# Products that nobody reads, put into TensorE's waits at nine places of a four-layer gated network

**Profiler page.** How to read it: one execution, slowest core, us unless ns; L and a number is a source line. 1 busy time by engine, 2 the same in 40 slices (tenths; PEclk the granted TensorE clock), 3 DMA queues, 4 the chain that set the end, 5 groups by cost and what they waited for, 6 DMA issues and landing times.

```text
span 703.9 us, 9911 instructions
## 1 busy us (share of the span) xinstructions
PE 607.5 (86%) x3313; PEld 440.0 (63%) x3313; DVE 503.8 (72%) x880; ACT 333.2 (47%) x524; POOL 296.9 (42%) x258
## 2 busy tenths in 40 slices
PE   5988988998789999999999999995798756599776
PEld 3556765554468888888888888873455422477453
DVE  6997767898575665657575656659789689954795
ACT  3763354777532433333343343332576438433683
POOL 4001323233434656656666656642234237410163
PEclk9998999999899999999999999997999879699996
DMA  8810003400206343333334333002000000000001
GB/s 285 296 71 30 1 1 129 198 1 1 91 0 202 112 145 125 134 127 104 127 122 148 118 127 104 30 1 89 1 1 2 0 2 0 1 1 0 1 15 46
DMA packets 26791, 52.62 MB, mean 75 GB/s; under 512 B 3218, under 2 KB 15588, under 8 KB 26372
## 3 DMA queue, kind: packets, MB, share of 16 engines
q1 hardware_dynamic: 26756, 52.17, 21.7%
HBM read 49.40 MB, written 2.76 MB: 74 GB/s over the span
## 4 chain that ended last, share of the span: by engine, by line
PE 51%; DVE 13%; ACT 6%; issue 2%; POOL 2%; DVEq 0%; ACTq 0%; POOLq 0%
PE ps L1955 25%; PE ps L1964 13%; PE ps L1859 2%; PE ps L2061 1%; PE ps L1721 1%; PE ps L2071 1%; DVE EX L1334 1%; DVE MX L1331 1%; ACT EX L932 1%; DVE T L1661 1%; PE ps L2090 1%; PE ps L2102 1%; PE ps L2139 1%; PE ps L2078 1%; POOL X L624 1%
## 5 line engine op out<-in xcount | busy, mean ns | idle before, releaser
L710 POOL TENSOR_TENSOR HE<-HE,CE 128x512 f32<-128x512 f32 x64 | 103.6, 1619 | 103.3 <-DVE HE L1447 96.8
L956 ACT ACTIVATE SGE<-ps 128x512 f32<-128x512 f32 x68 | 40.7, 598 | 159.0 <-PE ps L1955 159.0
L1447 DVE TENSOR_TENSOR HE<-SGE,ps 128x512 f32<-128x512 f32 x68 | 46.4, 682 | 86.4 <-ACT SGE L956 86.3
L1955 PE MATMUL ps<-LH,WH 128*128 128x512 f32 x272 | 84.4, 391 | 0.0
L1955 PE MATMUL ps<-LL,WH 128*128 128x512 f32 x272 | 84.1, 390 | 0.0
L1955 PE MATMUL ps<-LH,WL 128*128 128x512 f32 x272 | 83.7, 389 | 0.0
L1453 DVE TENSOR_TENSOR HLE<-HE,HHE 128x512 fp32r<-128x512 f32 x64 | 51.3, 801 | 15.3 <-ACT HHE L963 15.3
L1955 PEld LDWEIGHTS ps<-LL,WH 128*128 128x128 f32 x272 | 51.3, 189 | 10.8
L1955 PEld LDWEIGHTS ps<-LH,WH 128*128 128x128 f32 x272 | 51.3, 189 | 10.7
L1955 PEld LDWEIGHTS ps<-LH,WL 128*128 128x128 f32 x272 | 51.2, 188 | 10.7
L713 POOL TENSOR_TENSOR WL<-RAWE,WH 128x768 fp32r<-128x768 f32 x30 | 56.9, 1896 | 0.0
(11 more groups left out here) (317 smaller groups left out, 1299.8 us busy)
## 6 DMA issues: line engine op xcount, KB each, us to landing
CE<-comb SPq DMA_DIRECT2D x32, 512.0 KB, 3.9
RAWE<-in_moe SPq DMA_DIRECT2D x34, 384.0 KB, 4.3
W2F<-in_w SPq DMA_DIRECT2D x1, 3072.0 KB, 13.2
W2S<-in_w SPq DMA_DIRECT2D x8, 384.0 KB, 4.4
RAWGU<-in_wgu SPq DMA_DIRECT2D x1, 1408.0 KB, 6.4
X<-in_x SPq DMA_DIRECT2D x2, 512.0 KB, 4.0
CTXT<-in_ctxT SPq DMA_DIRECT2D x1, 1024.0 KB, 5.0
CTX<-in_ctx SPq DMA_DIRECT2D x1, 1024.0 KB, 8.2
```

Of the source, the lines that this page charges most:

```text
L710: nc.gpsimd.tensor_tensor(HE[:, g], HE[:, g], CE[:, slot, g * NB:(g + 1) * NB], ALU.mult).then_inc(ce_done, 1)
L956: nc.scalar.activation(SGE[:, q], ps[:, 2 * q, :], ACT.Silu).then_inc(silu_done, 1)
L1447: nc.vector.tensor_tensor(HE[:, q], SGE[:, q], ps[:, 2 * q + 1, :], ALU.mult).then_inc(up_done, 1)
L1955: last = nc.tensor.matmul(ps[:, 2 * q + m, :], w[:, slot, (2 * m + k) * P:(2 * m + k + 1) * P], x[:, k, g * NB:(g + 1) * NB], start=n == 0 ...
```

**Timings so far.**

| what | us |
|---|---|
| median of 3 runs (703.14 to 706.47) | 705.27 |
| the profiled execution, its own time | 705.7 |
| its span in the profile | 703.9 |
| TensorE (PE) busy | 607.5 |
| VectorE (DVE) busy | 503.8 |
| ScalarE (ACT) busy | 333.2 |
| GpSimd (POOL) busy | 296.9 |

**Computes.**

```python
x = x + tanh(g_xattn[0]) * wkv(time_decay, time_first, layernorm(x), ctx)       # a scan over 128 steps
x = x + tanh(g_ffn[0])   * qlinear_ffn(layernorm(x))                            # integer weights, silu(gate) * up, 704 wide
x = x + tanh(g_xattn[1]) * causal_attention(layernorm(x), ctx, ctx)             # 16 heads of 16
x = x + tanh(g_ffn[1])   * moe(layernorm(x))                                    # softmax router, 3 of 8 groups, 6 of 32 experts, one shared
x = x + tanh(g_xattn[2]) * cross_attention(layernorm(x), ctx)                   # q and out projection on rounded int8 values
x = x + tanh(g_ffn[2])   * bit_ffn(layernorm(x))                                # int8 activations, ternary weights, rms norm, 1024 wide
x = x + tanh(g_xattn[3]) * attention(layernorm(x), ctx + own keys, ctx + own values)
x = x + tanh(g_ffn[3])   * qdq_ffn(layernorm(x))                                # int8 on both sides, 704 wide
def _qdq(x):
    s = jnp.maximum(jnp.max(jnp.abs(x), axis=-1, keepdims=True) / 127.0, 1e-08)
    return jnp.clip(jnp.round(x / s), -127.0, 127.0) * s
```

**Change tried.** A function waits for a count of a semaphore and then issues products of an identity with a constant bf16 tile, 512 columns each, into a bank of PSUM that holds nothing that is still to be read. The program of TensorE calls it at nine places, each time ahead of a wait that was there before; the counts are those of steps that come ahead of the awaited one. The other engines' programs are unchanged.

```diff
--- before.py
+++ after.py
@@ -1708,6 +1708,12 @@
 
         @block.tensor
         def _(pe):
+            def keep_busy(bank, producer, count, n=2):
+
+                pe.wait_ge(producer, count)
+                for _ in range(n):
+                    nc.tensor.matmul(ps[:, bank, :], IDENTB[:], CAUSAL[:].rearrange("p a t -> p (a t)"), start=True, stop=True)
+
             def transpose_ln(n, pairs=range(PAIRS), bank=0, source=ln_ready, count=None):
 
                 count = B * n if count is None else count
@@ -1761,6 +1767,10 @@
                 if b % 2:
                     last.then_inc(fold_psum, 1)
             pe.wait_ge(fold_evac, KC * 2)
+            for n in range(2):
+                keep_busy(5, wkv_guess, 2 * n + 2)
+            for n in range(3):
+                keep_busy(5, yT_ready, n + 1)
             for b in range(B):
                 pe.wait_ge(yT_ready, 2 * (KC - 1) + b // PAIRS + 1)
                 if b >= 2:
@@ -1836,6 +1846,10 @@
             pe.wait_ge(wround_ready, 4 + NT3 + 2)
             transpose_weights(GU_GROUPS, GU_GROUPS + 2, 0)
             pe.wait_ge(wT_ready, GU_GROUPS)
+            keep_busy(2, f0_h, 2 * NH0 - 1)
+            keep_busy(2, f0_hi, 2 * NH0 - 1)
+            keep_busy(2, f0_h, 2 * NH0)
+            keep_busy(2, f0_lo, 2 * NH0 - 1, 1)
             down_l0(1)
             transpose_weights(GU_GROUPS + 2, len(WGROUPS), 0)
             pe.wait_ge(wamax_ready, 3)
@@ -1885,6 +1899,8 @@
                         transpose_ln(2, SECOND_HALF, 6)
                     if s == 0 and a == 1:
                         transpose_q(SECOND_HALF)
+                        keep_busy(7, at_keys, 16 * a + 2)
+                        keep_busy(7, at_shift, 16 * a + 1)
                     if s == 2 * B:
 
                         pe.wait_ge(at_exp, 16 * a + s)
@@ -1926,7 +1942,11 @@
 
 
             pe.wait_ge(gw_lo, 1)
+            keep_busy(6, at_out, 2 * B)
             pe.wait_ge(x_new, 3 * B)
+            keep_busy(6, moments_ready, 4 * B - 1)
+            keep_busy(6, moments_ready, 4 * B)
+            keep_busy(6, rstd_ready, 2 * 3 + 2)
             passes = [(x, w, k) for x, w in ((LH, GWH), (LL, GWH), (LH, GWL)) for k in range(KC)]
             transpose_ln(3)
             for g in range(2):
@@ -2007,6 +2027,14 @@
                 last.then_inc(moe_back, 1)
 
 
+            for b in range(B - 2, B):
+                keep_busy(7, x_new, 3 * B + b + 1)
+            keep_busy(7, moments_ready, 5 * B - 1)
+            keep_busy(7, moments_ready, 5 * B)
+            keep_busy(7, rstd_ready, 2 * 4 + 1)
+            for b in range(PAIRS):
+                keep_busy(7, ln_ready, 4 * B + b + 1)
+            keep_busy(7, rounded, 1)
             for b in range(B):
                 if b == PAIRS:
                     transpose_q(FIRST_HALF)
@@ -2045,6 +2073,13 @@
                 last.then_inc(proj_psum, 1)
 
 
+            for b in range(2, B):
+                keep_busy(6, x_new, 4 * B + b + 1)
+            keep_busy(6, moments_ready, 6 * B)
+            keep_busy(6, rstd_ready, 2 * 5 + 1)
+            for b in range(PAIRS):
+                keep_busy(6, ln_ready, 5 * B + b + 1)
+            keep_busy(6, rounded, B + 1)
             transpose_ln(5, FIRST_HALF, 4, rounded, B)
             pe.wait_ge(w2_tern, 3 * B)
             pe.wait_ge(x_new, 5 * B)
@@ -2061,6 +2096,11 @@
                             last = nc.tensor.matmul(ps[:, 2 * j + m, :], QT[:, k, b * P:(b + 1) * P],
                                                     WT2[:, m, k * HID2 + j * NB:k * HID2 + (j + 1) * NB], start=k == 0, stop=k == KC - 1)
                     last.then_inc(f2_psum, 1)
+            for b in range(B - 3, B):
+                keep_busy(6, f2_h, 2 * b + 2)
+                keep_busy(6, f2_amax, b - 1)
+            for b in range(B - 2, B):
+                keep_busy(6, f2_weighted, b + 1)
             for b in range(B + 1):
                 if b < B:
                     pe.wait_ge(f2_rounded, b + 1)
@@ -2140,6 +2180,10 @@
                     last.then_inc(s3_out, 1)
 
 
+            for b in range(B - 2, B):
+                keep_busy(0, x_new, 6 * B + b + 1)
+            for b in range(2):
+                keep_busy(0, rounded, 2 * B + b + 1)
             transpose_ln(7, FIRST_HALF, 2, rounded, 2 * B)
             for b in range(B + 3):
                 if b < B:
@@ -2156,6 +2200,11 @@
                         last.then_inc(done, 1)
                 if b == 1:
                     transpose_ln(7, SECOND_HALF, 6, rounded, 2 * B)
+                if b == B:
+                    keep_busy(0, f3_gate_scaled, B)
+                    keep_busy(2, f3_up_scaled, B)
+                if b == B + 1:
+                    keep_busy(0, f3_h, B)
                 if b >= 3:
                     h = b - 3
                     pe.wait_ge(f3_hT, 2 * (h + 1))
@@ -2170,6 +2219,8 @@
                     last.then_inc(f3_down, 1)
                 if 2 <= b < B + 2:
                     h = b - 2
+                    if h == B - 1:
+                        keep_busy(2, f3_scales, B)
                     pe.wait_ge(f3_rounded, h + 1)
                     if h == 0:
                         pe.wait_ge(x_new, 7 * B)
```

**Predicted.** TensorE was taken to wait for chains on VectorE, ScalarE and GpSimd, then run at half clock. Of 15 us, 10 kept, 1.5 lost to late pairs, part going to VectorE's next wait: 8 net, 697 us, range 690 to 704.

**Outcome.** Run time stayed within half a per cent, down by 0.32%.

The changed kernel takes 703.38 us (median of 20 runs, 700.74 to 705.90), the kernel before 706.39 us beside it (20 runs, 701.60 to 707.90): 3.0 us less, ratio 0.9968 with a 95% interval of 0.9954 to 0.9982. The ratios here are not the quotients of the two medians (0.9957 in this case); the two differ by up to about 1 us of gain. The profiled execution took 704.3 us, and its span is 702.3 us.

A forecast was written before the change was run, and what follows sets the result against it.

The forecast's parts named there:

- 15 us of work at half clock on the path: Over all places, TensorE's first work behind waits runs at half clock; holding every gap would win some 15 us.
- the clock kept in two thirds of it: Over all gaps, the added products were expected to keep the clock in about two thirds, winning 10 us.
- 1.5 us lost to pairs that start late: Over all places, some 1.5 us expected lost to pairs of products that start just before the awaited step.
- these pieces lie on the chain that ended last: TensorE's half-clock transposes and router products behind idle gaps were claimed to lie on the last-ending chain; no separate size.
- 2 + 2 + 1.8 + 1.5 = 7.3: Estimated wins: WKV and first fold 2 us, router with transposes 2, layer 2's gate 1.8, layer 3's gate and up 1.5.
- 2.4, 2.4 and 1 us: Estimated wins: start of second attention 2.4 us, four pieces at the end 2.4, last down products of layer 0 1.
- 2 us won there: Router with its transposes: 0.9 + 1.2 = 2 us to be won, its twelve products taking 3.88 us against 2.72.
- 1.8 us that the forecast had: Layer 2's gate: 0.9 + 0.9 = 1.8 us to be won if the gap is held.
- 2 us forecast: WKV and first fold: 2 us to be won if the gap is held.
- 1.5 us forecast: Layer 3's gate and up: 1.5 us to be won if the gap is held.
- 1.6 us forecast: Layer 2's transposes: 1.6 us to be won; sixteen took 3.65 us where two times 1.04 would do.
- Pairs as a danger: In nine places, too few columns let the clock fall; each pair delays awaited work about 1 us, giving about 710 us.

**Why the prediction was too high.**

The forecast was 697 us: 15 us of work at half clock on the path, the clock kept in two thirds of it, 1.5 us lost to pairs that start late, 8 us net. Measured were 703.38 us against 706.39 us, 3.0 us. The direction was right, the size was not. The step that failed is "these pieces lie on the chain that ended last". At four of the nine places it did not hold, or what TensorE gained was lost at once: the first fold, the router, layer 2's gate and layer 3's gate. The sum had put 2 + 2 + 1.8 + 1.5 = 7.3 of its 15 us there, before its discount. With products at these four alone the kernel took 707.54 us against 706.52 us (ratio 1.0013, 0.9996 to 1.0031), no gain; with products at the other five alone 699.85 us, 6.7 us less than before.

**The main cause of the 3.0 us: the clock was held behind waits whose next work ends the chain.** With the added waits and no products the kernel took 706.86 us against 706.52 us, so it is the products that win. The products from layer 2's queries to the start of the second attention, and those at the end, put alone into the kernel before, gave 702.31 us against 706.20 us (ratio 0.9959, 0.9935 to 0.9983), as much as all nine places. VectorE runs the same instructions in the same order in every kernel, so what a place wins shows in how much earlier its later instructions start. In all five kernels that have these products, profiled once each, that is 1.5 us at the first and 2.2 us at the second place; at layer 0's last down products it is 1.5 us, in five of five as well. The forecast had 2.4, 2.4 and 1 us there: the end was right, the second attention's start was sized too high, layer 0's products too low. That the first two places alone carry the change's gain is not shown: the changed kernel without their products still took 703.05 us, 3.2 us less than before.

**The main cause of the shortfall, as far as it is shown: the router's pairs stood ahead of work that was ready.** The forecast counted 2 us won there. The twelve products did run at the full clock, but the added waits on the second half's layer norm came ahead of the first half's transposes, which had run 3 us earlier in that gap. With those pairs moved behind the first half's transposes the kernel took 700.90 us (ratio 0.9918, 0.9896 to 0.9940), 2.5 us better than the change and half of the 5 us that were missing; without them 702.48 us. The forecast's term for lost time, 1.5 us, thought only of a pair's length and not of what is queued behind its wait. Over the router itself VectorE falls 1.1 us behind with the pairs as placed and 0.1 with the order mended. Not all of the 1.0 us need be the order: two of three profiles without any product there fall 0.7 and 0.9 us behind too.

**Where the pieces were not on the chain.** The profile of the kernel before could have told part of it. Its chain that ended last goes back to 182.78 us and no further, so it shows nothing of the first fold at 50 us. At layer 3's gate TensorE's first eight transposes, at half clock (662.04 us, 1.92 us long), are not in it; it runs over VectorE, GpSimd and then ScalarE (start us, us, what):

```profile
664.88 2.08 ACT LN L1065 x4
666.97 1.28 ACT L1110
...
669.06 1.61 ACT LN L1071 x4
```

At layer 2's gate the transposes are in that chain, and TensorE won what the forecast said: eight fell from 1.97 to 1.04 us. But VectorE had the second half's layer norm still to do before it could use the result. VectorE's timeline of the kernel before (start us, us, instructions):

```profile
571.26 1.14 DVE L1176 TENSOR_SCALAR LN<-LN,INV 128x256 f32<-128x256 f32 x4
...
577.11 0.23 DVE L1564 TENSOR_SCALAR USC<-DEQ,NWC 128x4 f32<-128x4 f32 x1
577.86 1.41 DVE L1597 SCALAR_TENSOR_TENSOR H<-ps,USC,S 128x512 f32<-128x512 f32 x2 [0.52 <-ACT S L1034]
```

and of the changed kernel:

```profile
572.23 1.14 DVE L1176 TENSOR_SCALAR LN<-LN,INV 128x256 f32<-128x256 f32 x4
...
578.08 0.23 DVE L1564 TENSOR_SCALAR USC<-DEQ,NWC 128x4 f32<-128x4 f32 x1
578.34 1.41 DVE L1597 SCALAR_TENSOR_TENSOR H<-ps,USC,S 128x512 f32<-128x512 f32 x2
```

From L1176 to L1597 it takes 6.60 us before and 6.11 us after: 0.5 us arrives, the idle 0.52 us ahead of L1597, of the 1.8 us that the forecast had. VectorE was the next limit, at once.

At the first fold (2 us forecast) VectorE comes 0.3 to 0.4 us later in all five profiles that have products there. In three of the five the granted clock was full from 49 to 60 us, where it was 0.69 before, and still nothing was won. The last pair waits for the very count that the real work waits for, not for a step ahead of it, and so stands in front of that work: the fold's first transposes start at 49.88 us in the changed kernel, at 49.52 us before. VectorE's timeline at the fold, in the changed kernel:

```profile
48.69 1.29 DVE L1237 SCALAR_TENSOR_TENSOR KP<-AA,BB 128x512 f32<-128x512 f32 x2
50.39 0.88 DVE L1242 SCALAR_TENSOR_TENSOR X<-ps,TG,X 128x256 f32<-128x256 f32 x2 [0.40 <-PE ps L1779]
```

Before, the second of these starts at 50.06 us, with the first at 48.69 us as here. Three of the four profiles without products there fall 0.2 to 0.3 us behind a few instructions later, so the pair costs 0.4 us at most. At layer 3's gate (1.5 us forecast) the last pair waits for the awaited count too; the 0.2 us that VectorE is late behind it are gone by 671 us.

**"The clock is kept in two thirds of the gaps" was about right and still misled.** Time at half clock fell from 79 to 41 us in the profiles. It was not kept ahead of layer 2's transposes (1.6 us forecast): the pairs there leave gaps of 0.9 and 1.7 us, and in all five profiles that have them the clock falls ahead of the sixteen transposes or at their start. They took 2.89 to 3.68 us there, and 3.36 to 3.67 us in the kernels without. And the clock falls and rises in other places from one execution to the next, those without added products included. In the changed kernel's profile the first attention's end, the experts' start and the second attention's end lost 1.0, 1.1 and 0.6 us that way; over the profiles of nine kernels the same instructions of these three stretches move by 1.0, 2.2 and 1.6 us. A profile of before with a slow stretch is no promise of one in the next run: at layer 0's last products the 1.5 us came in two of the four kernels without any product there. The kernel before alone spreads from 701.60 to 707.90 us, and in the runs whose clock was noted its mean was 0.937 to 0.953. The Trainium skill, page "TensorE: Matmul & The Clock Gate", Part 1 (The HAM clock gate), says that the number of slow products of one kernel varies from run to run with the gate's phase at the kernel's start. The runs agree in that the share of half clock varies (0.937 to 0.953); the phase itself shows in none of them.

**Pairs as a danger** (710 us if the gaps were filled too thinly) did not come for the kernel: the time at half clock halved, and the pairs that stood in front of awaited work cost 0.4 us at most at the first fold and nothing that lasted at layer 3's gate, not 1 us at nine places. Nine times 1 us would also have been 714 us and not 710.

**What stays open.** The parts add up to more than the whole. Five places alone gave 6.7 us and the other four -1.0; the two places from layer 2's queries and at the end gave 3.9 us and all others 3.2; the whole gave 3.0. The intervals are 2 to 3.4 us wide, so some of this may be spread. Whether the router's order also raises the odds of a slow start of the experts, where most of the rest of its 2.5 us lay in the profiles of the changed and the mended kernel, is not settled: three of the four profiles with the pairs as placed start the experts slowly, one does not.

**What to carry to other kernels.**

Products that keep the clock up pay where TensorE's next work ends the chain by itself; where the next engine is already late, at most its idle time is won (0.5 of 1.8 us at layer 2's gate). Tie them to steps well ahead of the awaited one, not to its own count, and look at what else stands behind the wait in TensorE's order: work that was ready must stay in front. One profile shows one draw of the clock, so judge a place by several profiles with and without it.

**What was not expected.**

The half clock can come back a little later instead of going away. In the changed kernel's profile layer 2's gate ran at full speed up to 577 us, TensorE was busy only 1.72 of the next 3 us, and then the clock fell. Stretches of that profile (A:B us, length, busy us of PE, PEld, DVE, ACT, POOL, PEclk, DMA share, GB/s):

```profile
570.00:577.00 7.00, 6.01 (x32) 2.83 (x29) 6.69 (x19) 2.51 (x4) 0.56 (x1) 1.00 0.00 0
577.00:580.00 3.00, 1.72 (x10) 1.21 (x12) 2.68 (x8) 2.25 (x4) 0.00 (x0) 0.93 0.00 0
580.00:584.00 4.00, 3.73 (x10) 0.99 (x8) 1.49 (x2) 2.15 (x3) 0.00 (x0) 0.62 0.00 0
```

That cost 1.4 us, more than the 0.5 us won there. Of the five profiles with products at this place two show it, and of the four without none. That the faster gate brings the fall is not shown: in the changed kernel without the products of the second attention's start and of the end, TensorE was busy 1.72 us in the same 3 us, and the clock stayed full.

At layer 3's gate it is plainer. When each fall of the clock is placed by what VectorE runs at that moment, and told in the time of the kernel before, it comes at 662 us in that kernel and in all four others without products there. With products it comes at 669 to 671 us in four of five profiles and not at all in one. These four lose 0.1 to 0.8 us in the loop behind the gate, those without products nothing more than before.
